# Group statistics kept in SBUF instead of stored to and loaded from DRAM

## The diff under test

The statistics of the outputs are written by VectorE into a tile (`stats1`, `stats3`, 128 partitions x 2 images x 2 numbers) that stays allocated over all stages. The modes stage reads it in place. The LSTM stage gathers its four groups of 32 partitions with four VectorE copies. The stores, the loads and their semaphores are gone.

```diff
@@ conv_phase
-        grp_o = sb("grp_o", [P, 2])
...
-            sp.sem_inc(grp_stored, 16)
...
-                sp.wait_ge(grp_ready, n + 2)
-                sp.dma_start(image(stats, n).rearrange("b c s -> (b c) s"), grp_o[0:C, :]).then_inc(grp_stored, 16)
-
             image_loop(sp, body)
             for o in range(4):
                 sp.wait_ge(stored[o], NB * 16 * (4 * S + (o == 3)) + 1)
-            sp.wait_ge(grp_stored, (NB + 1) * 16)
...
             def output_norm(c, cp, n):
 
                 dve.wait_ge(ostat, n * HC + 4)
-                dve.wait_ge(grp_stored, n * 16)
                 dve.sem_inc(passed, 1)
-                mean(c, cp, agg_o, ost, grp_o)
+                of = stats[:, max(n - 1, 0)]
+                mean(c, cp, agg_o, ost, of)
                 dve.wait_ge(p2v, cp.next())
-                chained(c, v.tensor_copy(grp_o[:, 1:2], sm[:, 1:2]))
-                dve.sem_inc(grp_ready, 1)
+                chained(c, v.tensor_copy(of[:, 1:2], sm[:, 1:2]))
@@ modes_phase
-        st = sb("st", [C, NB, 2])
+        st = stats[0:C]
...
-            sp.dma_start(st[:], stats.rearrange("b c s -> c b s")).then_inc(setup, 16)
...
-            pe.wait_ge(setup, 64)
+            pe.wait_ge(setup, 48)
...
-            dve.wait_ge(setup, 64)
             chained(v.tensor_scalar(veps[:], st[:, :, 1], EPS, None, ALU.add))
@@ lstm_phase
-            for half in range(2):
-                for g in range(NB):
-                    sp.dma_start(st[both[half].start + C * g:both[half].start + C * (g + 1)], stats[g]).then_inc(setup, 16)
...
-            act.wait_ge(link, 1)
+            act.wait_ge(link, 2)
             nc.scalar.activation(root[:], veps[:], ACT.Sqrt).then_inc(root_ready, 1)
-
-            act.wait_ge(setup, 16 * 2 * NB)
             act.wait_ge(cleared, 1)
...
-            dve.wait_ge(setup, 16 * 2 * NB)
+            for q in range(2 * NB):
+                ins = v.tensor_copy(st[C * q:C * (q + 1)], stats[C * q:C * (q + 1), q % NB])
+            chained(ins)
             chained(v.tensor_scalar(veps[:], st[:, 1:2], EPS, None, ALU.add))
@@ program
-    stats1 = nc.dram_tensor("stats1", (NB, C, 2), F32).ap()
-    stats3 = nc.dram_tensor("stats3", (NB, C, 2), F32).ap()
...
+        stats1, stats3 = (whole.enter_context(nc.sbuf_tensor(f"stats{k}", [P, NB, 2], F32)) for k in (1, 3))
```

More of the change, by code:

```diff
@@ L157, in conv_phase @@
         nb_ready = sem("nb_ready")
-        grp_ready = sem("grp_ready")
-        grp_stored = sem("grp_stored")
         g_ready = sem("g_ready")
@@ L1056, in lstm_phase @@
         through = sums[:, 0, 0, 1, 0]
-        setup = sem("setup")
         link = sem("link")
```

## The program it belongs to

```python
def _gn(v, G=16, eps=1e-5):
    B_, C_, H_, W_ = v.shape
    g = v.reshape(B_, G, C_ // G, H_, W_)
    m = jnp.mean(g, axis=(2, 3, 4), keepdims=True)
    s = jnp.var(g, axis=(2, 3, 4), keepdims=True)
    return ((g - m) / jnp.sqrt(s + eps)).reshape(v.shape)

# x: (16, 32, 256, 256) float32
x = x + _L0_conv_ref(_gn(x), L0_conv_weight)                              # 3x3, weights +1 or -1
x = x + _L1_conv_ref(_gn(x), L1_conv_weights1, L1_conv_weights2)          # 16x16 Fourier modes
x = x + _L2_conv_ref(_gn(x), L2_conv_w1, L2_conv_b1, L2_conv_w2, L2_conv_b2)  # 3x3, taps predicted from the means
x = x + _L3_conv_ref(_gn(x), L3_conv_W2, L3_conv_b2, L3_conv_W1, L3_conv_b1)  # row LSTM, a scan over 256 columns
```

## Baseline

| | before |
|---|---|
| time, median of 3 runs | 1431.84 us (1429.99 to 1433.66) |
| the profiled execution | 1426.61 us, span of its slowest core 1424.8 us |
| granted TensorE clock, 8 cores | 0.927 to 0.941 |
| busy: TensorE, VectorE, ScalarE | 73%, 58%, 47% |
| stages open at (first instruction) | modes 243.3 us, layer 2 about 343.7 us, LSTM 649.3 us |
| statistics store, issue to landing | 2.6 / 2.7 / 3.0 us (least, median, most of 4) |
| image store (128 KB), issue to landing | 2.4 us, median |
| statistics load of the modes stage, issue to landing | 9.7 us |
| statistics loads of the LSTM stage, issue to landing | 1.5 / 6.0 / 6.6 us (4 loads) |

### One profiled run, no edit

One profiled execution on the slowest core, in us unless ns is written; L12 is line 12 of the kernel. 1 busy time (PEld: TensorE's weight loads), 2 busy tenths in 40 slices (PEclk: granted clock), 3 DMA queues, 4 the chain that ended last, 5 costly groups with the idle time before them and its releaser, 6 DMA issues.

```text
span 1424.8 us, 18783 instructions; the slowest of 8 cores (1414.6 to 1424.8 us)
## 1 busy us (share of the span) xinstructions
PE 1039.3 (73%) x6472; PEld 707.7 (50%) x6472; DVE 828.0 (58%) x2632; ACT 667.2 (47%) x1926; POOL 44.1 (3%) x45
## 2 busy tenths in 40 slices
PE   0499996661879899995677666667888777777772
PEld 0233332341644343335666666667777666666661
DVE  4466333354644464333445665666877777887883
ACT  0143342403536633441333333336776776776773
POOL 0000000002420000000000000000000000000000
PEclk9999998665989999997999999999998998999995
DMA  9597594969922224447980303030300300301204
GB/s 195 112 248 190 122 300 91 266 154 160 203 65 61 58 59 97 104 98 135 201 152 1 60 1 60 1 60 1 60 2 1 60 1 11 50 1 25 36 1 59
DMA packets 241310, 126.88 MB, mean 89 GB/s; under 512 B 140128, under 2 KB 240032, under 8 KB 241184
## 3 DMA queue, kind: packets, MB, share of 16 engines
q1 hardware_dynamic: 230352, 119.62, 40.8%
q0 software_dynamic: 1408, 4.49, 1.2%
q10 hardware_dynamic: 9456, 1.57, 0.8%
HBM read 70.56 MB, written 50.59 MB: 85 GB/s over the span
## 4 chain that ended last, share of the span: by engine, by line
DVE 24%; ACT 13%; PE 11%; issue 4%; DMA 2%; SPq 0%; DVEq 0%
PE sums_ls L1226 8%; ACT gate_ls L1249 7%; DVE ig_ls L1326 5%; DVE hid_ls L1339 5%; DVE cell_ls L1329 5%; DVE fc_ls L1323 4%; ACT tc_ls L1261 4%; DVE chunk_ls L1371 2%; DMA img_ls<-x 2%; PE sums_ls L1201 1%; PE sums_ls L1211 1%; ACT hid_ls L1257 1%; DVE chunk_ls L1385 1%; ACT edge_ls L1276 1%; DVE cell_ls L1349 0%
## 5 line engine op out<-in xcount | busy, mean ns | idle before, releaser
L1226 PE MATMUL sums_ls<-hid_ls,wh 128*128 128x128 f32 (+3 forms) x1568 | 280.1, 303 | 197.8 <-ACT hid_ls L1257 104.2
L1226 PEld LDWEIGHTS sums_ls<-hid_ls,wh 128*128 128x128 f32 x1568 | 215.0, 199 | 255.4 <-DVE hid_ls L1339 137.0
L363 PE MATMUL cps_l<-xb_l,wf_l 128*64 128x512 f32 x744 | 334.5, 603 | 0.0
L1249 ACT ACTIVATE gate_ls<-sums_ls,bias 128x128 f32<-128x128 f32 (+27 forms) x784 | 224.7, 332 | 147.7 <-PE sums_ls L1226 140.7
L1201 PE MATMUL sums_ls<-img_ls,wx 128*128 128x128 f32 (+10 forms) x1344 | 213.7, 276 | 3.0 <-DMA img_ls<-x 3.0
L515 ACT ACTIVATE oc_l<-cps_l,nb_l 128x512 f32<-128x512 f32 x128 | 88.0, 687 | 232.9 <-PE cps_l L363 217.7
L1201 PEld LDWEIGHTS sums_ls<-img_ls,wx 128*128 128x128 f32 x1344 | 189.8, 198 | 3.2 <-DMA img_ls<-x 1.8
L1261 ACT ACTIVATE tc_ls<-cell_ls 64x77 f32<-64x77 f32 (+27 forms) x392 | 108.5, 277 | 165.7 <-DVE cell_ls L1329 165.7
L361 PE MATMUL cps_l<-xa,wf_l 128*64 128x512 f32 x384 | 178.8, 613 | 5.6 <-issue 5.1
L1339 DVE SCALAR_TENSOR_TENSOR hid_ls<-gate_ls,tc_ls 64x93 f32<-64x93 f32 (+27 forms) x512 | 120.6, 235 | 90.6 <-ACT tc_ls L1261 87.1
L691 DVE BATCH_NORM_STATS2 ost_l<-oc_l 128x6 f32<-128x512 f32 x128 | 82.1, 683 | 144.9 <-ACT oc_l L515 144.3
(11 more groups left out here) (165 smaller groups left out, 796.5 us busy)
## 6 DMA issues: line engine op xcount, KB each, us to landing
x<-oc_l SPq DMA_DIRECT2D x252, 128.0 KB, 2.4
out_dram<-chunk_ls SPq DMA_DIRECT2D x15, 1024.0 KB, 16.0
img_ls<-x SPq DMA_DIRECT2D x6, 2048.0 KB, 31.3
xa<-in_x_dram SPq DMA_DIRECT2D x32, 256.0 KB, 11.5
xa_l<-in_x_dram SPq DMA_DIRECT2D x32, 256.0 KB, 8.2
xa<-x SPq DMA_DIRECT2D x8, 1024.0 KB, 10.8
xh_md<-x SPq DMA_DIRECT2D x8, 1024.0 KB, 12.6
xa<-x SPq DMA_DIRECT2D x32, 256.0 KB, 10.0
```

The lines of the kernel that those rows point to most:

```text
L363: ins = nc.tensor.matmul(cps[2 * C:P, b], wf[u][:, dw], copy_b[:, :, dw:dw + W], **f)
L1226: nc.tensor.matmul(sums[:, c, m % 2, k, 0:width(c, t), tau], tile(wh, k), hid[:, (t - 1) % RING, r0:r0 + width(c, t)], start=False, stop=T ...
L1249: nc.scalar.activation(gate[k][:, r0:r1], sums[:, c, t // BATCH % 2, k, 0:r1 - r0, t % BATCH], ACT.Tanh, bias=bias[:, k:k + 1]).then_inc(g ...
```

## Forecast, written ahead of the run

The prediction took the kernel to be bound at the affected seams by waiting for transfers, not by an engine. Terms 5.0 + 0.4 + 2.05 = 7.4 us, of which 7.2 kept, gave 1424.6 us, between 1420.5 and 1429.

## Timing with the edit

The edit saved 1.4% of the run time.

| | before | after |
|---|---|---|
| time, median | 1430.91 us (4 runs, 1427.4 to 1433.66) | 1411.82 us (4 runs, 1407.67 to 1443.59) |
| ratio to the kernel before | | 0.9858, 95% interval 0.9823 to 0.9893 |
| the profiled execution | 1426.61 us | 1407.67 us |

One run of the changed kernel (1443.59 us), one of a later variant (1468.1 us) and two of the kernel before that ran beside the experiments were disturbed and are left out of the ratios; without them the medians would be 0.2 to 0.4 us lower. The change brought 19.1 us by the medians, 1.4%. I had forecast 7.2 us.

A forecast was written before the change was run, and what follows sets the result against it.

The forecast's parts named there:

- Step 1: End of each convolution stage: without the statistics store the stage closes on its last image stores; 2.5 us at each, 5.0 us.
- Step 2: Start of the modes stage: the next stretch is held by transfers, so only one issue slot is gained, 0.4 us.
- Step 3: Start of the LSTM stage: image loads set the pace and, without four statistics loads ahead, come 2.05 us earlier.
- The other side: LSTM opening: TensorE's granted clock rises later, some 23 steps stay at 2.6 us, about 1436.5 us; no separate chance given.
- VectorE's four copies: Start of the LSTM stage: the copies, 0.16 us each by VectorE's small copies, are hidden.

## Looking back

### Why the prediction was wrong

The direction was right and the size was not: 1424.6 us forecast, 1411.82 measured, below the 1420.5 that I gave as the lower end.

**The main cause.** The kernel before wrote the two statistics of 32 channels to DRAM as 32 pieces of 8 bytes side by side in 256 bytes. Such stores finish late and hold up other transfers, image rows still on their way to DRAM as well as the next stage's loads. With these stores alone put back into the changed kernel, it took 1424.4 us instead of 1411.8. With the same 32 pieces laid 512 bytes apart it took 1412.9 us. So some 11.5 us of the 19.1 us gained come from where these pieces lie and nothing else (11.4 by the means over all cores). An ordinary store and its wait, the kind of cost that I had forecast, is worth 3.0 to 4.6 us by these means, and the loads 1.6.

**Step 1: the end of each convolution stage, forecast 2.5 us at each of two seams.** The mechanism (the stage can't close before the store is down) was right, the size wrong. The last image rows were down even sooner than I had reckoned: 1.9 us after their issue at 643.4, near 645.3, where I wrote 646.4. But I took the landing from the slowest core alone, 2.6 to 3.0 us. On the other cores of the same execution it was up to 7.4 us at these two seams. Over all eight cores the medians of the seams (from the last evacuation of a convolution stage to the first DMA issue of the next stage) fell from 9.7 to 5.7 us and from 9.3 to 5.2 us, 4.0 and 4.1 us. With stores of the same pieces 512 bytes apart they are 6.9 and 6.9 us, so an ordinary store and its wait account for some 1.2 to 1.7 us of each, and the packing for the rest.

**Step 2: the modes stage, forecast 0.4 us for one issue slot.** This is the step that failed. Reading that the stage is held by its loads was right, but I then let the loads move by the slot only. They were also being held by the packed statistics stores, issued before the stage opened. On the slowest core before, the packets begun in the stage's first 3 us kept the DMA engines busy in full and moved 32 GB/s; a constant of 32 KB took 5.0 us to land, against 2.1 to 4.1 us on the cores of the changed kernel. The stage became 4.8 us shorter (97.5 to 92.7 us, medians). The proof that the hold doesn't need the wait: with the stores put back and the wait for them moved to the end of the kernel, it took 1424.7 us, the same as with the wait, and the modes stage grew from 96.5 to 99.8 us. Nor need the store be the core's own, or still be unreported: on the slowest core before, its own store had been reported down at 242.8 us, before the first of the slow loads was issued at 243.3, and on other cores image rows were late that should have been down before their core's store was issued (with the packed stores alone put back, a last row took 6.2 us where 1.8 to 2.1 is usual). Which core's store holds which transfer isn't shown.

**Step 3: the LSTM opening, forecast 2.05 us for four issue slots.** The median gain from the opening up to the seventh step was 2.7 us. The slots were sized well: with the five small loads alone put back, reading a constant, the two stretches around the seams (last evacuation of layer 0 to the first matmul of layer 2, and last evacuation of layer 2 to the seventh LSTM step) grew by 2.7 us, where I had 2.45 for all five, and the whole kernel's median was 0.7 us above the changed one. The rest is most likely held loads again. In the kernel before three of the four statistics loads of the slowest core took about 6 us to land; read from a constant, with no store ahead, such loads took 1.5 to 1.8 us on the slowest core and at most 3.0 on any.

**Why the page didn't warn me.** In the kernel before the cost shows in two places by turns. The slowest core, whose store was reported down after 3.0 us, had a short seam (8.8 us) and a modes stage of 100.7 us, with slow loads. The core whose store was reported after 7.4 us had a seam of 13.1 us and a modes stage of 94.2 us, with quick loads. The profile's page shows only the first kind, and there the store looks cheap and the loads look bound by bandwidth. Seam and modes stage together were 107.0 to 109.5 us on seven of the eight cores and 102.6 on the eighth; in the changed kernel they are 96.7 to 101.3.

**The other side** that I named, a granted clock that rises later in the LSTM opening, didn't come; the clock was up earlier. On the slowest core before, the granted clock was 0.50 (1.2 GHz) from 664 to 670 us, and the first two steps took 2.6 and 2.7 us. On all eight cores of the changed kernel the first six steps follow each other in 2.1 us, and from 646 us on the slowest core's granted clock was 1.00 (2.4 GHz). This gave nothing by the seventh step, which waits for image part 1 in both kernels. (The 1436.5 us of this rival was also a slip: 23 steps of 0.5 us on 1424.6 make 1436.1.) That VectorE's four copies are hidden was right: TensorE still waits for image part 0 after them.

**What stays open.** By the two stretches, stores that are not slow (512 bytes for each partition, spread pieces, one piece), with their wait, still cost 3.1 to 5.9 us together, but the kernels' times lie only 0.2 us below to 3.0 us above the changed kernel's; the means over all cores say 3.0 to 4.6 us. With stores and loads put back separately, 13.3 of the 19.1 us are found again by the kernels' times and 16.0 of 19.2 by the means. Whether a load that reads the bytes just stored costs more wasn't tried. Where in the path from DMA engine to DRAM the packed writes are held isn't visible in these traces, nor was it tried how the cost grows with the number of pieces or at which distance it ends. The spread pieces also each start at a multiple of 512 bytes from the first, and the packed ones don't, so alignment isn't separated from neighbourhood. One 256-byte piece and 512 bytes of distance are both free of the hold.

### What to carry to other kernels

Many small pieces written side by side to DRAM, one or two numbers from each partition, are to be suspected even when they are 256 bytes in all: keep them in SBUF, write them from one partition in one piece, or lay them 512 bytes apart. Don't judge such a store by its landing on the slowest core, nor by the wait for it: look at all cores, and at whether the transfers issued before and after it move. When a stage begins with its DMA engines busy and few GB/s, ask what the stage before it wrote last.

### What the runs showed of the hardware

- Thirty-two writes of 8 bytes into the same 256 bytes of DRAM took 2.6 to 8.3 us to be reported down at the ends of the stages (kernel before, and stores alone put back). The same pieces 512 bytes apart took 1.3 us on all cores, and 32 pieces of 512 bytes 1.4 us.
- Around such stores, reads of unrelated DRAM tensors stand nearly still. With the stores not waited for, loads issued from 240.1 us on moved 45, 4, 0, 0 and 35 GB/s in five windows of 2 us on one core, and then 642 GB/s. A load issued by ScalarE was held as well as those of SyncE, which issued the store (10.5 us to land, against 2.3 to 4.3 in the changed kernel).
- A core's transfers can be late before its own packed store is issued. Some of the last four image rows at a stage end took 2.7 to 6.4 us to land at 16 of 48 stage ends with packed stores; at 80 stage ends without, all took at most 2.5 us.
- The report of a store is not the end of the hold: on a core whose packed store was reported down at 242.8 us, constants issued from 243.3 us on took 5.0 and 7.0 us to land.
- A packed store of 256 bytes can be reported as late as 7.4 us after its issue with every row before it already down, and SyncE then waited 7.0 us for it (a core of the kernel before). By the Trainium skill, page "DMA: Bandwidth & Descriptors", section "Anatomy of one DMA — SWDGE (gpsimd) path", a semaphore can't fire until the last byte is confirmed landed in the target memory, which is said there of the GpSimd path. A late report fits this for the stores here, issued by SyncE, but the traces don't separate the writing from its confirmation.
